# Softmax on VectorE: the subtraction moved ahead of the preceding step's sum, in a chunked cross-attention kernel

**Profile.** How to read it: one execution, slowest core, us unless ns; L and a number is a source line. 1 busy time by engine, 2 the same in 40 slices (tenths; PEclk the granted TensorE clock), 3 DMA queues, 4 the chain that set the end, 5 groups by cost and what they waited for, 6 DMA issues and landing times.

```text
span 1128.5 us, 67619 instructions
## 1 busy us (share of the span) xinstructions
PE 1088.4 (96%) x29976; PEld 715.3 (63%) x29976; DVE 1034.6 (92%) x1906; ACT 852.1 (76%) x1482; POOL 882.6 (78%) x840
## 2 busy tenths in 40 slices
PE   6999999999999999999999999999999999999982
PEld 4666666666666666666666666666666666666651
DVE  4999999999999999999999999999999999999983
ACT  5777687777878778687787868778687787878764
POOL 2678788778778888788788778888788788778773
PEclk9999999999999999999999999999999999999987
DMA  4222243332423324243332434324243332423224
GB/s 131 69 70 87 81 137 100 118 114 86 151 85 120 115 97 144 80 136 103 117 121 80 143 88 125 115 97 144 79 136 103 114 120 85 152 84 119 87 70 150
DMA packets 66948, 122.86 MB, mean 109 GB/s; under 512 B 8288, under 2 KB 9312, under 8 KB 66656
## 3 DMA queue, kind: packets, MB, share of 16 engines
q1 hardware_dynamic: 66656, 118.52, 33.1%
HBM read 84.94 MB, written 33.55 MB: 105 GB/s over the span
## 4 chain that ended last, share of the span: by engine, by line
PE 93%; DVE 3%; issue 2%; ACT 1%; DMA 1%; POOL 0%; SPq 0%; ACTq 0%; DVEq 0%; POOLq 0%
PE ring_bank L692 42%; PE ring_bank L812 15%; PE t_bank L767 13%; PE o_bank L753 10%; PE s_bank L728 9%; PE s_bank L719 4%; DVE probs L607 1%; DMA w_rows<-in_L_xattn_W_in_dram 1%; ACT w_t L550 0%; DVE pt_lo L619 0%; DVE row_max L594 0%; DVE row_sum L600 0%; POOL z_sb L422 0%; DVE q_sb L587 0%; DVE stats L641 0%
## 5 line engine op out<-in xcount | busy, mean ns | idle before, releaser
L462 POOL TENSOR_TENSOR probs<-probs,row_inv 128x512 f32<-128x512 f32 x256 | 270.7, 1058 | 110.2 <-DVE row_inv L614 110.1
L507 ACT ACTIVATE pt_hi<-t_bank 128x512 f16<-128x512 f32 x256 | 154.6, 604 | 187.6 <-PE t_bank L767 187.6
L594 DVE TENSOR_REDUCE row_max<-s_bank 128x8 f32<-128x512 f32 x256 | 175.3, 685 | 49.4 <-PE s_bank L728 47.0
L428 POOL TENSOR_TENSOR v_sb<-v_whole,v_sb 128x512 f16<-128x512 f32 x128 | 148.4, 1159 | 70.2 <-ACT v_whole L501 68.7
L422 POOL TENSOR_TENSOR z_sb<-y_sb,x_sb 128x512 f32<-128x512 f32 x128 | 163.0, 1273 | 21.1 <-DVE y_sb L631 12.6
L607 DVE TENSOR_TENSOR probs<-s_bank,row_max 128x512 f32<-128x512 f32 x256 | 174.4, 681 | 0.0
L619 DVE TENSOR_TENSOR pt_lo<-t_bank,pt_hi 128x512 f16<-128x512 f32 x256 | 166.6, 651 | 8.1 <-ACT pt_hi L507 5.9
L767 PE MATMUL t_bank<-ident,probs 128*128 128x128 f32 x1024 | 168.9, 287 | 4.7 <-DVE pt_lo L619 3.0
L600 DVE TENSOR_REDUCE row_sum<-probs 128x8 f32<-128x512 f32 x256 | 173.0, 676 | 0.0
L454 POOL TENSOR_TENSOR ctx_lo<-ctx_raw,ctx_hi 128x512 f16<-128x512 f32 x127 | 145.6, 1168 | 30.5 <-ACT ctx_hi L475 30.3
L539 ACT ACTIVATE probs<-probs 128x512 f32<-128x512 f32 x256 | 162.7, 636 | 4.4 <-DVE probs L607 3.7
(11 more groups left out here) (62 smaller groups left out, 2147.8 us busy)
## 6 DMA issues: line engine op xcount, KB each, us to landing
ctx_raw<-in_ctx_dram SPq DMA_DIRECT2D x128, 256.0 KB, 3.1
x_sb<-in_x_dram SPq DMA_DIRECT2D x128, 256.0 KB, 3.1
mask<-in_mask_Bx1x_ff_dram SPq DMA_DIRECT2D x64, 256.0 KB, 3.2
out_dram<-w_rows SPq DMA_DIRECT2D x64, 256.0 KB, 2.4
out_dram<-w_t SPq DMA_DIRECT2D x64, 256.0 KB, 2.3
w_rows<-in_L_xattn_W_in_dram SPq DMA_DIRECT2D x3, 256.0 KB, 5.7
w_rows<-in_L_xattn_W_out_dram SPq DMA_DIRECT2D x1, 256.0 KB, 6.4
b_in_col<-in_L_xattn_b_in_dram SPq DMA_DIRECT2D x1, 3.0 KB, 5.1
```

The costliest lines, as they stand in the source:

```text
L462: pool.tensor_tensor(p3, p3, inv, ALU.mult).then_inc(normed, 1)
L594: dve.tensor_reduce(by_row(row_max[r % 2]), s_rows(r), AX.X, ALU.max).then_inc(max_done, 1)
```

**Starting point.**

| | us |
|---|---|
| median of 3 runs | 1129.86 (1129.76 to 1131.29) |
| the profiled execution, its own time | 1130.24 |
| its span in the profile | 1128.5 |
| TensorE (PE) busy | 1088.4 (96%) |
| VectorE (DVE) busy | 1034.6 (92%) |
| GpSimd (POOL) busy | 882.6 (78%) |
| ScalarE (ACT) busy | 852.1 (76%) |
| TensorE in the chain that ended last | 93% |
| VectorE in that chain | 3% |

**Computes.**

```python
def _chunk_attn(q, k, v, masks, W_in, b_in, W_out, b_out):
    ...
    qh = proj(q, Wq, bq)
    kh = proj(k, Wk, bk)
    vh = proj(v, Wv, bv)
    scale = 1.0 / jnp.sqrt(jnp.asarray(Dh, q.dtype))
    scores = jnp.einsum('bnqhd,bnkhd->bnhqk', qh, kh) * scale
    km = masks[:, 0, :].reshape(N, nc, CHUNK)
    scores = scores + jnp.where(km[:, :, None, None, :] > 0, 0.0, NEG)
    attn = jax.nn.softmax(scores, axis=-1)
    out = jnp.einsum('bnhqk,bnkhd->bnqhd', attn, vh).reshape(N, T, C)
    out = out @ W_out.T + b_out
    out = out.transpose(0, 2, 1) * masks
    return out
out = _chunk_attn(x, ctx_4096, ctx_4096, mask, W_in, b_in, W_out, b_out) + x
mu = jnp.mean(out, axis=2, keepdims=True)
var = jnp.mean(jnp.square(out - mu), axis=2, keepdims=True)
return (out - mu) * jax.lax.rsqrt(var + EPS)
```

**Modification.** In VectorE's program for a step, two blocks change places: the subtraction for step r now stands directly behind the maximum for step r, and the sum for step r-1 stands behind it, directly ahead of the reciprocal that reads it. The waits move along with their operations, and no operation is added or taken out.

```diff
                     wait(dve, at, scored, SB, r + 1)
                     dve.tensor_reduce(by_row(row_max[r % 2]), s_rows(r), AX.X, ALU.max).then_inc(max_done, 1)
-                r = scores_of(at, 1)
-                if r is not None:
-                    p3 = probs[r % 4][:, :].rearrange("p (a k) -> p a k", k=CHUNK)
-
-                    wait(dve, at, exp_done, SB, r + 1)
-                    dve.tensor_reduce(row_sum[r % 2][:, :], p3, AX.X, ALU.add).then_inc(sum_done, 1)
                 r = scores_of(at)
                 if r is not None:
                     p4 = probs[r % 4][:, :].rearrange("p (b a k) -> p b a k", b=2, k=CHUNK)
...
                     wait(dve, at, turned, SB, r - 3)
                     dve.tensor_tensor(p4, s_rows(r), by_row(row_max[r % 2]).unsqueeze(3).to_broadcast([P, 2, 4, CHUNK]),
                                       ALU.subtract).then_inc(shifted, 1)
+                r = scores_of(at, 1)
+                if r is not None:
+                    p3 = probs[r % 4][:, :].rearrange("p (a k) -> p a k", k=CHUNK)
+
+                    wait(dve, at, exp_done, SB, r + 1)
+                    dve.tensor_reduce(row_sum[r % 2][:, :], p3, AX.X, ALU.add).then_inc(sum_done, 1)
                 r = scores_of(at, 1)
                 if r is not None:
 
```

**Forecast.** TensorE was taken to set the pace, with VectorE becoming the bound in pairs lacking slack. 16 us for 40 pairs plus 2 us for short pairs made 1130 + 18 = 1148 us, range 1133 to 1165.

**Outcome.** Run time went up by 0.96%.

| | before | after |
|---|---|---|
| median, us | 1130.57 (4 runs) | 1141.10 (4 runs, 1138.59 to 1143.86) |
| ratio to before | | 1.0096 [1.0076, 1.0117] |
| the profiled execution, its own time | 1130.24 | 1138.59 |
| its span | 1128.5 | 1136.7 |
| VectorE busy | 1034.6 | 1077.8 |

The kernel became about 1% slower. No operation was added, yet VectorE's busy time rose by 43.2 us.

A forecast was written before the change was run, and what follows sets the result against it.

The forecast's parts named there:

- Each exposed dependency costs 0.14 us, and four of them 0.56 us in a pair of steps: VectorE, subtraction directly behind maximum and reciprocal behind sum: 0.14 us per wait, four per pair, 0.56 us more VectorE time.
- 88 pairs absorb it, and 40 pairs lose 0.4 us each, 16 us: VectorE's slack: 88 of 128 step pairs show a wait for scores; the other 40 lose some 0.4 us each, 16 us.
- the 18 us of the sum: Total loss over the kernel: 16 us from 40 pairs plus 2 us for the short pairs among the 88.
- Nothing else on VectorE changes: VectorE's other operations: unstated assumption that their lengths stay; the prediction gave no size for it.
- TensorE will wait for pt_lo: Ahead of the o_bank matmuls: VectorE becomes the bound there; pt_lo comes 0.28 us later, within 0.57 us, alone costing nothing.
- The earlier exponential and the normalization bring nothing: Possible gain: the exponential may start earlier, but it and the normalization are off the chain, so no gain.
- The other side, a handover half as dear and the time at 1131 us: VectorE handover costs about half the estimate, slack takes nearly all, time stays 1131 us; within 0.2% had chance 0.14.

**Why the prediction held, and which of its sizes missed.**

The time went from 1130.6 to 1141.1 us; forecast were 1148 us, 1133 to 1165. The main cause, as forecast, is that VectorE became the bound. Its occupied time is counted here from start to start of its operations, waits left out. Over 236 steps of the steady part it was 936.9 us before and 1002.7 us after, while TensorE needs 997.7 us there; with the change the stretch took 1007.1 us, nearly all of it VectorE's. Of the 65.8 us more, two exposed dependencies in each step (an operation directly behind the one that it must wait for) made some 51 us, and a mask operation that the change doesn't touch made 15.1 us. Every variant with up to 982 us kept the old time, whichever the order. With three small operations a step added to the old order VectorE carried 988.6 us and the kernel lost 0.5%. There TensorE kept 84% of the chain that ended last, against 19% after the change, and the subtraction was delayed as well, so that loss isn't shown to come from the load alone.

**Each exposed dependency costs 0.14 us, and four of them 0.56 us in a pair of steps.** Right in mechanism, somewhat large. From the start of the maximum to the next start it went from 0.602 to 0.715 us, and from the start of the sum from 0.592 to 0.710. The forecast took the handover from TensorE to VectorE, 0.06 us, for one within VectorE; the measured one is 0.034 us behind the end of the first operation. Two in each step make 0.23 us, 59 us over the kernel against 72 forecast. With one of the two hidden again, by putting `pt_lo` between sum and reciprocal, the kernel took 1127.8 us and the loss was gone; the mask operation was 13.7 us shorter in that kernel as well.

A page of the Trainium skill, "VectorE: DVE Perf Modes", section "The DRAIN you can't avoid", says of eight tensor_copy operations, with a semaphore after each or after the last alone, that "the semaphore costs nothing extra here". This trace shows a cost where an operation waits for the semaphore of the one directly ahead of it: it starts 0.03 us behind the end of that one, and 0.08 us before the end where the awaited operation stands one further back. No run here left the semaphore out.

**88 pairs absorb it, and 40 pairs lose 0.4 us each, 16 us.** This term missed, and with it the 18 us of the sum; 10.5 were measured. The slack isn't settled pair by pair: with two small operations a step VectorE carried some 43 us more and lost nothing, so pairs with room make up for pairs without. The visible waits of 47.0 us also understated it: every wait also hides 0.08 us of overlap, and shorter gaps aren't listed; counted so, the slack was some 61 us in 236 steps. The dependencies took some 51 us of that, net of small changes of neighbours. Not quite all of it is of use, as the kernel with 988.6 us lost time with 9 us nominally free.

**Nothing else on VectorE changes.** This was taken without being said, and it was wrong. The mask operation, one in four steps and untouched by the diff, went from a mean of 0.795 us to 1.021, 14.5 us in all. It is slowed whenever a GpSimd operation that started first still has over 0.1 us to run, and then ends 0.28 us behind that operation; this happened to 37 of 64 before and to 63 of 64 after. The overestimate of the two other terms hid the missing one: that the sum came near was in part luck. With the new order and a reduction of the same size in its place, which stayed at 0.68 us, the kernel took 1130.6 us, as before the change. With two small operations a step in the old order, the mask operation was longer by 16.7 us as well and the time didn't move. So its growth costs nothing by itself. What it costs on top of both dependencies was not measured alone: the reduction took off 21.9 us, where the growth was 15.1 us.

The Trainium skill describes this in "SBUF — State Buffer", section "Who interferes with whom": a tensor_scalar in a two-port mode and a GpSimd operation exclude each other, the one that starts first goes on, and a tensor_reduce on trn2 never contends. The traces agree: the mask operation took 0.42 us when it was first (GpSimd's then took 1.42 in place of 1.16 us) and up to 1.35 us when it was second, and the reduction kept to 0.63 to 0.68 us. That the mask operation runs in such a mode is inferred from its 0.42 us, as the profile doesn't name modes.

**TensorE will wait for pt_lo.** Right: 9.7 us in 24 places ahead of the value matmuls, against 3.3 us in 6, and VectorE has 60% of the chain that ended last.

**The earlier exponential and the normalization bring nothing.** Right for the exponential: ScalarE's wait for the subtraction was 3.7 us before and 2.3 us after. The later reciprocal did shift GpSimd's work, though: its wait for it rose from 110.1 to 171.3 us. That idle time costs nothing by itself, but the mask operation now meets GpSimd nearly every time. Why it does is open: with the reciprocal later still, behind `pt_lo`, GpSimd's wait was as long (172.1 us), and the mask operation met it 41 times of 64 and kept about its old mean, 0.783 us. So it is not the length of that wait that counts; a shift of the two engines against each other fits the timelines, and no run separated it.

**The other side, a handover half as dear and the time at 1131 us.** It didn't come. With 0.115 us for each dependency and the mask operation at its old length VectorE would have carried 987.6 us, between the 982 us that cost nothing and the 988.6 us of the kernel that lost 0.5%. How near the time would have come to 1131 us was not tried.

**What to carry to other kernels.**

On an engine with little slack, keep an independent operation between each writer and its reader: here two adjacent pairs cost 0.23 us in each step without any new instruction. Before moving anything on such an engine, add up its occupied time from start to start over many steps and compare it with the pace of the engine that bounds; loads up to 982 of 998 us were free here, and kernels with 989 and 1003 us were slower, so the last per cent of room should not be counted on. Then look for operations whose length depends on another engine, by their shortest and longest time and not their mean, because a shift of a few tenths of a us can lengthen an operation that nobody touched.

**What the runs showed of the hardware.**

- An operation of 128x512 that waits for the one directly ahead of it starts 0.03 us behind its end; where the awaited one stands one further back, it starts 0.08 us before the end of its neighbour. Start to start, that is 0.115 us more.
- Reading every second element first didn't take the mask operation out of GpSimd's way: 0.45 to 1.31 us, median 1.04, as in the dense form.
- A reciprocal of 8 columns between two long VectorE operations has a duration of 0.19 us in the profile, but two of them a step added only 0.11 us in all, and a third 0.06 us. What an added small operation costs is read from the distances between starts, not from its duration.
